# Projections of a local-attention model: fewer and later stack loads, third parts stored by GpSimd

## What was changed

SyncE loads one quad's stacks instead of two during the projections, after the sixth unit's stores instead of the fourth's. The loads of a quad are 16 transfers instead of 23: all of Q in one, K in three that each repeat one part, Qm in four and Km in eight, and no row of zeros. GpSimd issues the stores of the third parts itself, with semaphores of their own. The second quad's stacks are loaded by GpSimd at the start of the attention phase, and TensorE waits for them there.

```diff
-LOADS = 2 * PARTS + 1 + 16
+LOADS = 1 + PARTS + 12
...
 def load_stacks(sp, a, scratch, Q, K, Qm, Km, b, j, done):
...
-        return v.rearrange("a i d h t -> (a i) d (h t)")
+        return v.rearrange("a i d h t -> (a i d) (h t)")
...
+    sp.dma_start(Q[0:KROWS, :, :].rearrange("p h t -> p (h t)"),
+                 quad(0).unsqueeze(0).broadcast_to([PARTS, PARTS * DH, 4 * T])).then_inc(done, 16)
     for i in range(PARTS):
         rows = slice(i * PARTS * DH, (i + 1) * PARTS * DH)
-        sp.dma_start(Q[rows, :, :].rearrange("p h t -> p (h t)"),
-                     quad(0)[i:i + 1].broadcast_to([PARTS, DH, 4 * T])).then_inc(done, 16)
-        sp.dma_start(K[rows, :, :].rearrange("p h t -> p (h t)"), quad(1)).then_inc(done, 16)
-    sp.dma_start(Q[KROWS:KROWS + 1, :, :].rearrange("p h t -> p (h t)"), a["zeros"].bitcast(BF16)).then_inc(done, 16)
+        sp.dma_start(K[rows, :, :].rearrange("p h t -> p (h t)"),
+                     quad(1)[i * DH:(i + 1) * DH].unsqueeze(0).broadcast_to([PARTS, DH, 4 * T])).then_inc(done, 16)
...
     for h in range(4):
+        group = slice(32 * h, 32 * h + 32)
+        sp.dma_start(Qm[group, :], head(0, h).unsqueeze(0).broadcast_to([2, 2 * DH, T])).then_inc(done, 16)
         for i in range(2):
-            sp.dma_start(Qm[32 * h + 16 * i:32 * h + 16 * i + 16, :], head(0, h)[i:i + 1].broadcast_to([2, DH, T])).then_inc(done, 16)
-            sp.dma_start(Km[32 * h + 16 * i:32 * h + 16 * i + 16, :], head(1, h)).then_inc(done, 16)
+            half = slice(32 * h + 16 * i, 32 * h + 16 * i + 16)
+            sp.dma_start(Km[half, :], head(1, h)[i * DH:(i + 1) * DH].unsqueeze(0).broadcast_to([2, DH, T])).then_inc(done, 16)
...
 # project_phase, ScalarE
                         if u >= SLOT:
-                            act.wait_ge(stored[(u - SLOT) // 4][u % 2], 16 * PARTS * 2)
+                            act.wait_ge(stored[(u - SLOT) // 4][u % 2], 16 * 2 * 2)
+                            act.wait_ge(third_stored[(u - SLOT) // 4][u % 2], 16 * 2)
...
 # project_phase, GpSimd
                 nc.gpsimd.tensor_tensor(parts[:, u % SLOT, 2, :], rest[:, u % 2, :], parts[:, u % SLOT, 1, :],
                                         ALU.subtract).then_inc(part3, 1)
-            pool.wait_ge(part3, 2 * N)
+                pool.wait_ge(part3, u + 1)
+                pool.dma_start(part_rows(u, 2), parts[:, u % SLOT, 2, :]).then_inc(third_stored[u // 4][u % 2], 16)
...
 # project_phase, SyncE
-                for i in range(PARTS):
-
-                    dst = scratch[u % 2, n // 2, i, :, :, (n % 2) * 512:(n % 2 + 1) * 512].rearrange("d h t -> h d t")
-                    sp.wait_ge((part1, part2, part3)[i], u + 1)
-                    sp.dma_start(dst, parts[:, u % SLOT, i, :]).then_inc(stored[n // 2][u % 2], 16)
-                if u == 3:
+                for i in range(2):
+                    sp.wait_ge((part1, part2)[i], u + 1)
+                    sp.dma_start(part_rows(u, i), parts[:, u % SLOT, i, :]).then_inc(stored[n // 2][u % 2], 16)
+                if u == 5:
                     sp.wait_ge(zeroed, 2)
                     for which in range(2):
-                        sp.wait_ge(stored[0][which], 16 * PARTS * 2)
-                    for quad in range(2):
-                        load_stacks(sp, a, scratch, Q[quad], K[quad], Qm[quad], Km[quad], 0, quad, stacks)
+                        sp.wait_ge(stored[0][which], 16 * 2 * 2)
+                        sp.wait_ge(third_stored[0][which], 16 * 2)
+                    load_stacks(sp, a, scratch, Q[0], K[0], Qm[0], Km[0], 0, 0, stacks)
...
 # attention_phase, TensorE
-                    if u == 0 and not (isinstance(q.n, int) and q.n + ahead < 2):
+                    if u == 0 and not (isinstance(q.n, int) and q.n + ahead < 1):
                         pe.wait_ge(stack_in[q.slot(ahead)], q.stack(ahead))
...
 # attention_phase, GpSimd
+            load_stacks(pool, a, scratch, Q[1], K[1], Qm[1], Km[1], 0, 1, stack_in[1])
             body(pool, turn)
```

More of the change, by code:

```diff
@@ L1041, in head @@
         at = slice(4 * j + h, 4 * j + h + 1) if isinstance(b, int) else bass.ds(j * 4 + h, 1)
-        return v[:, 0:2, :, at, :].rearrange("a i d h t -> (a i) d (h t)")
+        return v[:, 0:2, :, at, :].rearrange("a i d h t -> (a i d) (h t)")
     for h in range(4):
+        group = slice(32 * h, 32 * h + 32)
+        sp.dma_start(Qm[group, :], head(0, h).unsqueeze(0).broadcast_to([2, 2 * DH, T])).then_inc(done, 16)
         for i in range(2):
-            sp.dma_start(Qm[32 * h + 16 * i:32 * h + 16 * i + 16, :], head(0, h)[i:i + 1].broadcast_to([2, DH, T])).then_inc(done, 16)
-            sp.dma_start(Km[32 * h + 16 * i:32 * h + 16 * i + 16, :], head(1, h)).then_inc(done, 16)
+            half = slice(32 * h + 16 * i, 32 * h + 16 * i + 16)
+            sp.dma_start(Km[half, :], head(1, h)[i * DH:(i + 1) * DH].unsqueeze(0).broadcast_to([2, DH, T])).then_inc(done, 16)
 def project_phase(nc, m, a, stream, V, Y, Q, K, Qm, Km, scratch):
@@ L1081, in project_phase @@
         stored = [[sem(f"stored{b}{i}") for i in range(2)] for b in range(B)]
+        third_stored = [[sem(f"third_stored{b}{i}") for i in range(2)] for b in range(B)]
         stacks, zeroed = sem("stacks"), sem("zeroed")
@@ L1086, in project_phase, with part_rows @@
         cen_bank, var_bank, qk_bank, v_bank = m.bank[0:2], m.bank[2:4], m.bank[4:7], m.bank[7]
+        def part_rows(u, i):
+            n = u // 2
+            return scratch[u % 2, n // 2, i, :, :, (n % 2) * 512:(n % 2 + 1) * 512].rearrange("d h t -> h d t")
         @block.tensor
@@ L1209, in _ @@
                 n = u // 2
-                for i in range(PARTS):
-                    dst = scratch[u % 2, n // 2, i, :, :, (n % 2) * 512:(n % 2 + 1) * 512].rearrange("d h t -> h d t")
-                    sp.wait_ge((part1, part2, part3)[i], u + 1)
-                    sp.dma_start(dst, parts[:, u % SLOT, i, :]).then_inc(stored[n // 2][u % 2], 16)
-                if u == 3:
+                for i in range(2):
+                    sp.wait_ge((part1, part2)[i], u + 1)
+                    sp.dma_start(part_rows(u, i), parts[:, u % SLOT, i, :]).then_inc(stored[n // 2][u % 2], 16)
+                if u == 5:
                     sp.wait_ge(zeroed, 2)
                     for which in range(2):
-                        sp.wait_ge(stored[0][which], 16 * PARTS * 2)
-                    for quad in range(2):
-                        load_stacks(sp, a, scratch, Q[quad], K[quad], Qm[quad], Km[quad], 0, quad, stacks)
+                        sp.wait_ge(stored[0][which], 16 * 2 * 2)
+                        sp.wait_ge(third_stored[0][which], 16 * 2)
+                    load_stacks(sp, a, scratch, Q[0], K[0], Qm[0], Km[0], 0, 0, stacks)
             for b in range(1, B):
                 for which in range(2):
-                    sp.wait_ge(stored[b][which], 16 * PARTS * 2)
-            sp.wait_ge(stacks, 2 * 16 * LOADS)
+                    sp.wait_ge(stored[b][which], 16 * 2 * 2)
+                    sp.wait_ge(third_stored[b][which], 16 * 2)
+            sp.wait_ge(stacks, 16 * LOADS)
             sp.wait_ge(loaded, 16 * 8)
@@ L1305, in stack @@
             def stack(self, ahead):
-                return (self.i + ((self.c + ahead) // SLOTS + (self.slot(ahead) == 2))) * (16 * LOADS)
+                return (self.i + ((self.c + ahead) // SLOTS + (self.slot(ahead) != 0))) * (16 * LOADS)
             def ring(self, local):
@@ L1675, in host_constants @@
 def host_constants():
-    return {"rot": rotary_tables(), "consts": constants(), "zeros": np.zeros((1, 4 * T // 2), np.float32)}
+    return {"rot": rotary_tables(), "consts": constants()}
 INPUTS = ("L0_attn_x", "L0_attn_Wq", "L0_attn_bq", "L0_attn_Wk", "L0_attn_bk", "L0_attn_Wv", "L0_attn_bv",
```

## The computation

```
x = x + 0.5 * ffn(layernorm(x))
x = x + attn(layernorm(x))        # 16 heads of 8 columns, T = 1024
x = x + 0.5 * ffn(layernorm(x))

def attn(x):
    q, k, v = (split_heads(x @ binarize(W).T + b) for W, b in ((Wq, bq), (Wk, bk), (Wv, bv)))
    att = softmax(q @ k.T / sqrt(8))
    return merge_heads(att @ v) @ binarize(Wp).T + bp
```

## Baseline

| what | before |
|---|---|
| time, median of 3 runs (lowest to highest) | 2778.11 us (2777.69 to 2780.77) |
| the profiled execution's own time | 2779.21 us |
| its span in the profile | 2777.2 us |
| PE busy | 2453.4 us, 88% |
| DVE (VectorE) busy | 2114.1 us, 76% |
| ACT (ScalarE) busy | 1438.5 us, 52% |
| POOL (GpSimd) busy | 826.5 us, 30% |

### Its profile

One profiled execution on the slowest core, in us unless ns is written; L12 is line 12 of the kernel. 1 busy time (PEld: TensorE's weight loads), 2 busy tenths in 40 slices (PEclk: granted clock), 3 DMA queues, 4 the chain that ended last, 5 costly groups with the idle time before them and its releaser, 6 DMA issues. The chain is left out here.

```text
span 2777.2 us, 46310 instructions
## 1 busy us (share of the span) xinstructions
PE 2453.4 (88%) x15724; PEld 1244.6 (45%) x15788; DVE 2114.1 (76%) x3000; ACT 1438.5 (52%) x2053; POOL 826.5 (30%) x632
## 2 busy tenths in 40 slices
PE   4799889988998856999999999978988999899887
PEld 2455555555555431222222222225555555555554
DVE  3777787778777546999999899737777777877774
ACT  2355445444544430776767677754544555454443
POOL 1333333333333133113232222014233333323331
PEclk8999999999999975999999999989999999999998
DMA  4111111111111023113132222011111111111111
GB/s 115 39 41 29 36 29 39 31 35 31 37 31 34 5 73 98 26 26 51 28 50 34 43 40 37 1 23 41 31 36 29 40 31 35 33 36 31 34 29 33
DMA packets 152040, 104.11 MB, mean 37 GB/s; under 512 B 95596, under 2 KB 129398, under 8 KB 149622
## 3 DMA queue, kind: packets, MB, share of 16 engines
q1 hardware_dynamic: 126774, 77.26, 12.0%
q0 software_dynamic: 21056, 24.06, 5.3%
q10 hardware_dynamic: 4097, 1.32, 0.2%
HBM read 34.74 MB, written 8.39 MB: 16 GB/s over the span
## 5 line engine op out<-in xcount | busy, mean ns | idle before, releaser
L1449 DVE TENSOR_REDUCE att_neg_half<-psum 128x1 f32<-128x512 f32 x1024 | 655.0, 685 | 30.4 <-PE psum L1351 28.4
L1424 ACT ACTIVATE att_probs<-psum 128x1024 f32<-128x1024 f32 x512 | 496.0, 1021 | 244.1 <-PE psum L1374 242.4
L951 POOL TENSOR_TENSOR f_rot<-f_rot 128x1024 f32<-128x1024 f32 x128 | 301.2, 2353 | 1023.6 <-DVE f_rot L806 1023.6
L956 POOL TENSOR_TENSOR f_diag<-f_neg_max,ident 128x1024 bf16<-128x1024 f32 x128 | 301.0, 2363 | 128.8 <-DVE f_neg_max L835 128.8
L687 ACT ACTIVATE f_log_ss<-f_ssc 128x16 f32<-128x16 f32 x128 | 27.6, 216 | 574.2 <-DVE f_ssc L815 574.2
L543 PEld LDWEIGHTS psum<-f_q_pad,f_k_blk 128*128 128x128 f32 x2048 | 268.9, 191 | 36.9
L1374 PE MATMUL psum<-Q,K 96*128 96x512 bf16 x1024 | 271.9, 388 | 10.8 <-issue 10.2
L495 PE MATMUL psum<-wqkv,f_hT 128*128 128x512 f32 (+1 forms) x512 | 252.0, 616 | 27.2 <-DMA f_hT<-xs 17.9
L1385 PE MATMUL psum<-att_probs,att_vq 128*9 128x512 f32 x2048 | 272.6, 605 | 0.6 <-ACT att_probs L1424 0.6
L543 PE MATMUL psum<-f_q_pad,f_k_blk 128*128 128x128 f32 x2048 | 269.9, 275 | 3.4
L827 DVE CAST f_q_rnd<-f_q_pad 128x1024 bf16<-128x1024 f32 x128 | 88.5, 692 | 192.8 <-ACT f_q_pad L701 192.8
(11 more groups left out here) (154 smaller groups left out, 4202.3 us busy)
## 6 DMA issues: line engine op xcount, KB each, us to landing
f_v_mix<-f_v_cur SPq DMA_DIRECT2D x256, 130.0 KB, 2.2
f_k_blk<-f_k_blk SPq DMA_DIRECT2D x128, 128.0 KB, 2.3
f_hT<-xs SPq DMA_DIRECT2D x64, 128.0 KB, 2.5
Q<-qk_parts POOLq DMA_DIRECT2D x42, 192.0 KB, 5.4
K<-qk_parts POOLq DMA_DIRECT2D x42, 192.0 KB, 6.1
qk_parts<-prj_parts SPq DMA_DIRECT2D x48, 128.0 KB, 2.4
Qm<-qk_parts POOLq DMA_DIRECT2D x72, 32.0 KB, 5.4
Km<-qk_parts POOLq DMA_DIRECT2D x72, 32.0 KB, 5.2
```

Of the source, the lines that this page charges most:

```text
L951: nc.gpsimd.tensor_tensor(rot[b][:, :], rot[b][:, :], rot2[b % 2][:, :], ALU.add).then_inc(add_done, 1)
L956: nc.gpsimd.tensor_tensor(diag[b % 2][:, :, :, :], neg_max[:, b, :].rearrange("p (j w) -> p w j", w=2).unsqueeze(3).broadcast_to([P, 2, PA ...
L1424: nc.scalar.activation(probs[u % 2][:, 2 * e:2 * e + 2, :], e_slot(e), ACT.Exp, scale=float(DH) ** -0.5).then_inc(e_done, 1)
L1449: last = nc.vector.tensor_reduce(neg_half[:, q.slot(ahead), row, kc:kc + 1], bank[:, :], AX.X, ALU.max, negate=True)
```

## Timing with the edit

Run time stayed within half a per cent, down by 0.23%.

The kernel after takes 2771.47 us (median of 8 runs, 2766.90 to 2777.34), the kernel before 2778.88 us in the same comparison. The ratio is 0.9977 with a 95% interval of 0.9966 to 0.9988, that is 6 us less (0.0023 x 2778.88), where 20 us less were forecast.

A forecast was written before the change was run, and what follows sets the result against it. The kernel was taken as held up in the projections by part-buffer slots, the last wait being SyncE's issue order. Saving 19 to 23 us, less 2 to 3 us for GpSimd, gave about 20 us less: 2758 us, range 2749 to 2768.

The forecast's parts named there:

- the units were held up by stores queued behind stack loads: Projections: ScalarE waited 31.7 us for stores of the parts, which SyncE issued only after two quads' stack loads, at 1040.66.
- 16 issues would take 10 to 14 us, scaled from 23 in 14.0: SyncE in the projections: 16 stack-load issues instead of 23 take about 10 to 14 us, the merged ones being longer.
- the loads would start a few us later than before, at about 1010: SyncE in the projections: loads start after the sixth unit's stores and the landing of GpSimd's third parts, about 1010.
- the forecast 1023: SyncE in the projections: the missing stores go out near 1023, after the stack loads are issued.
- the stores would land soon behind the loads, with ScalarE going on at 1028 to 1032: Projections: stores land behind loads still queued; ScalarE resumes at about 1028 to 1032 instead of 1051, saving 19 to 23 us.
- GpSimd's stores would cost 2 to 3 us: Projections: an issue of 0.8 us follows each third part, mostly hidden; 2 to 3 us on last four units and before memsets.
- The strongest way to the other side: Projections: a 128-piece store holds GpSimd some 3 us, each unit takes about 4.5 us there, time about 2786; slower: chance 0.03.
- the second quad would be free in the attention phase: Attention phase: the second quad's load moves to GpSimd, where the first quad's scan of maxima leaves it time.
- all this sums to about 20 us: Whole kernel: 19 to 23 us saved, GpSimd paying 2 to 3 us, sum about 20 us less.
- a shorter stage is a shorter kernel: Whole kernel: the about 20 us saved in the projections was taken as kernel time, giving 2758 us.

## Afterwards

### Why the prediction was wrong

The main cause first: the change gains about 18 us by loading one quad instead of two in the projections, and loses about 10 us again by its rewritten loads. Each of the 16 new loads starts with 2 or 3 copies, and while nothing else moves the DMA engines' mean busy share is that of 2 or 3 of their 16. With the second quad's load moved alone the kernel took 2761.45 us; with the whole change and the old 23 transfers 2763.46; with the whole change 2771.47; and with the 16 new transfers alone 2800.04, which is 19 us slower than the kernel before. With the whole change and only the order of the rows altered, so that the copies no longer come first, it took 2753.64 us.

- **That the units were held up by stores queued behind stack loads: right.** ScalarE's wait for stores was 31.7 us before and 19.8 after, and it fell to 12.7 us with one quad moved and nothing else changed.
- **That 16 issues would take 10 to 14 us, scaled from 23 in 14.0: this step failed.** They took 22.1 us. The step priced a transfer by its issue and let the merged ones be a little longer; it did not ask on how many DMA engines each runs. In the kernel with nothing but the new transfers, the DMA engines' mean busy share was 0.19 at 78 GB/s and then 0.13 at 51 while the loads ran, and the stores right after reached 0.79 at 227. 0.19 and 0.13 are 3 and 2 of 16, the number of copies at the head of each source. The Trainium skill states such a rule: by "DMA: Bandwidth & Descriptors", section "Why a DMA increments its semaphore by 16 and not by 1", a transfer gets the largest number of engines, at most 16, that divides the slowest dimension on both sides; the traces here agree with its 3 and 2. With the rows reordered so that each source starts with 24, 16 or 8 rows instead of 3 or 2 copies, the same transfers and bytes took 11.6 us to issue, inside the forecast 10 to 14. Of the new loads, those of K and Km stayed 3 and 8 transfers and only got their copies in front; those that were merged, Q and Qm, had them there before, too. So it is rather the new order of K and Km that costs the time than the smaller number; no run separates the two.
- **That the loads would start a few us later than before, at about 1010: wrong, and to the change's favour.** They started at 1005.59, 33.4 us after the issue of the Wq load, against 35.3 before. That hid part of the dearer issues: the stores went out at 1027.69, only 4.7 us later than the forecast 1023.
- **That the stores would land soon behind the loads, with ScalarE going on at 1028 to 1032: failed for the same reason as the issues.** ScalarE went on at 1037.17 and VectorE, behind it, at 1037.89. Counted from the Wq load, VectorE went on 13.1 us sooner than before, where 19 to 23 were forecast. The longest of SyncE's stores took 8.8 us to land, against 3.5 with the rows reordered; that they had to wait behind the loads on the crowded engines is argued from the shares, since no view shows single engines.
- **That GpSimd's stores would cost 2 to 3 us: near enough.** A store held GpSimd for 0.53 us instead of the estimated 0.8. From VectorE's going on to GpSimd's first closing memset it is 9.3 us in the kernel after and in the one with the old 23 transfers, which both store from GpSimd, and 7.3 in the kernel before and in the one with only one quad loaded, which do not: 2.1 us. VectorE's start in the attention phase follows the end of the memsets by 2.1 us in the kernel after and by 0.9 before, another 1.2 us; why is open. The strongest way to the other side, a store that holds GpSimd for 3 us, did not occur.
- **That the second quad would be free in the attention phase: right.** The time fell by 18 us with that move alone, and no wait of TensorE for a stack load is listed in the attention of that trace.
- **That all this sums to about 20 us: the terms give 16 to 21 (19 to 23 less 2 to 3), so 20 was near their upper end.** Measured, 13.1 us less 3.3 leave the 9.8 us by which the projections became shorter (93.9 to 84.1).
- **That a shorter stage is a shorter kernel: right in the medians, not in each execution.** The projections became 9.8 us shorter and the median 6 to 7 us. In the profiled execution 12 us were given back where the loop over the quads jumps, since the clock stayed at 1.2 GHz for longer after each jump. With the loop written out both kernels gained about 20 us and the ratio between them stayed 0.9977, so this is not where the forecast gain went. Whether the 2 to 3 us between stage and median have a cause, or are the spread of the medians, stays open.

### What to carry to other kernels

Fewer transfers need not be cheaper transfers: look at the DMA engines' busy share while a queue is held up, and if it stays near a small number of sixteenths, reorder the dimensions so that a broadcast's copies do not come first. Price a stage that waits for stores by when the queue in front of them is empty, not by when the issuing engine is free again. Judge an edit to one stage by that stage's own length, when jumps or the clock elsewhere move the whole by several us from one execution to the next.

### What the hardware showed that was not expected

- With nothing but the 16 new transfers in place of the 23, two quads' loads kept SyncE for 46.4 us in 32 issues, while the DMA engines were busy for only 0.17 of the time.
- VectorE's TENSOR_SCALAR of 128x512 f32 took 3.73 us instead of 0.47 when it met a GpSimd memset, and ended just behind that memset (985.05 and 984.77). The TENSOR_REDUCE ahead of it, under another memset, kept its 0.69 us in both kernels. The Trainium skill, "SBUF — State Buffer", section "Who interferes with whom", says that a tensor_scalar can take the port pair that VectorE shares with GpSimd and is then held for GpSimd's whole instruction, and that tensor_reduce does not; the trace agrees with both.
- A jump back of the loop costs more than the 3.4 us of standstill: behind the first jump the clock stays at 1.2 GHz for some 4 us in the trace before and some 13 in the one after. Written out, the same loop is 20 us shorter in both kernels.
